# A decoder layer on eight cores: output in two halves, a context turned through four banks, copies and scalings handed to other engines

## The chip, the cores and the metric

The kernel runs on the 8 cores of one Trainium2 chip, cores 0 to 3 on one die and 4 to 7 on the other. All run the same program on their own part of the input. The time is device microseconds of the slowest core, lower is better. Engines are named as in the profile: PE is TensorE's matmul, ACT is ScalarE, DVE is VectorE, POOL is GpSimd, SP is SyncE.

## What is computed

A decoder layer with a norm behind each of three parts: causal self-attention with 32 heads of 16, cross-attention with one head of 512 whose keys and queries are divided by their root mean square, and a feed-forward part whose rows are rounded to 8-bit codes. `x` is (2, 256, 512), the context (2, 512, 512).

```python
x = _layernorm(x + attn(x))
features_n = rmsnorm(ctx, fn_w)
Q = rmsnorm(x @ Wq_w.T + Wq_b, qn_w)
K = rmsnorm(features_n @ Wk_w.T + Wk_b, kn_w)
x = _layernorm(x + softmax(Q @ K.T / sqrt(512)) @ features_n)
...
qg, sg = _dynamic_quant(x_bf16, inv_gate)
inter = silu(quant_gemm(qg, sg, w_gate, s_wgate)) * quant_gemm(qu, su, w_up, s_wup)
qi, si = _dynamic_quant(clip(inter, -10, 10).bf16, inv_inter)
x = _layernorm(x + quant_gemm(qi, si, w_down, s_wdown))
```

## The kernel before

Each core takes 64 of the 512 rows of `x` as its queries, and for them all keys of its batch (256 rows of `x`, 512 of the context). Nothing is exchanged between cores. Rows of 512 are often kept folded: 64 rows by two halves on 128 partitions. Each engine's program is written out by hand in the order it runs, and semaphores (`done[...]`, `loaded[...]`) are the only link between engines; so the order on each engine is fixed, and an instruction whose wait isn't met holds all that stands behind it on its engine.

The stages, with the lines of the profile:

- Loads: SP issues all but two of the loads in one queue (L180 to L196, by the helper at L178): first, small (features and the mask columns), rest, wq, wv, context, and then the weights of later stages. ScalarE issues two of `first`.
- Self-attention: PE makes keys (L210), queries (`by_half`, L319), values (L248 for the first half, L242 from high and low parts for the second). DVE masks the scores and takes their maximum in `mask_scores` (L638); ACT exponentiates in `exps` (L503), eight times. Between them ACT takes squares and norms of the context rows (L521, L490, L491), copies weights of the cross keys rounded to a shorter format (`cross_weights_high`, L494) and copies the second half of the values out of PSUM (L567, which shows as L494).
- Context: POOL scales the context rows (L859), PE turns them in four parts through two banks (`turn_context`, L291), ACT takes the rounded high part (`context_high`) and DVE the rest (`context_low`, L650). PE multiplies high and low parts to cross keys (`cross_keys`, L311, 12 matmuls for each of four groups).
- DVE makes the reciprocals of the softmax sums (L726) and the spread denominators (L727, L734), picks each head's own part (`select_heads`, L663 to L666), multiplies the scaled context by its weights (`weigh_context`, L657), weighs the keys (`weigh_keys`, L673) and sums the keys' squares (`square_sum`, L683). PE mixes probabilities and values (`mix`, L277).
- Cross-attention: PE turns the queries (L414), sums the squares over the features (`key_norms`), makes the scores; DVE scales them (L775), ACT exponentiates.
- Feed-forward: rows are rounded (L799 to L802), turned (L452) and multiplied with gate and up (L460), which POOL has scaled before (L870); DVE multiplies gate, up and sigmoid (L811 to L818); the down product uses weights that POOL has scaled too (L874).
- End: DVE normalises the output (`normalise`, L677, called at L832) and SP stores it (L198).

Between the last stages PE runs trains of matmuls on zeros (`keep_busy`, L206), whose result nobody reads; the constants at line 40 are the lengths of the trains. The banks of PSUM are handed from use to use by hand (L119 to L127).

## Time and profile before

| what | us |
|---|---|
| three timed runs | 87.11, 88.41, 89.57; median 88.41 |
| the profiled execution | 87.65 |
| its span on the slowest core, core 3 | 85.9 |
| spans of all cores | 83.9 to 85.9 |
| busy on core 3 | PE 70.7, DVE 42.4, ACT 32.9, POOL 25.7 |

The span runs from a core's first to its last instruction. The profiled execution's time is 1.75 more than its longest span. Times within the span are counted from its start.

### The profile page before, as it was taken

Reading aid. Unit: us, or ns where it says so; the run is one execution under the profiler, and the core shown is the slowest. Engines: PE = TensorE matmul, PEld = TensorE weight load, DVE = VectorE, ACT = ScalarE, POOL = GpSimd, SP = SyncE. Lnnn points to the kernel's source line nnn. Section 1 sums busy time; section 2 is a strip of 40 time slices with the busy share of each in tenths; the row PEclk is TensorE's granted clock in tenths of the full one; section 3 lists DMA queues with packets and bytes.
Section 4 is the critical chain, followed back from the end, with each engine's and each line's share of the span. In section 5 each row is a group of like instructions: output and inputs, shape, how many; then the busy total and the mean of one; then the engine's idle time right before and its main releaser. Section 6 shows DMA issues by size and latency. Waiting matters only on the chain.

```text
span 85.9 us, 1243 instructions; the slowest of 8 cores (83.9 to 85.9 us)
## 1 busy us (share of the span) xinstructions
PE 70.7 (82%) x437; PEld 47.5 (55%) x437; DVE 42.4 (49%) x134; ACT 32.9 (38%) x95; POOL 25.7 (30%) x35
## 2 busy tenths in 40 slices
PE   0099899799988577999989999979699985997930
PEld 0078686343665354676766686626365963974520
DVE  0023000535955909999974726990314378257330
ACT  2322322277999999723203033035340202211020
POOL 6600000099926940950000008999000000000000
PEclk9999999999999999999999999999999999579999
DMA  0999999899999998999400000000000000000001
GB/s 15 321 192 273 338 332 340 282 347 367 320 363 359 297 132 274 252 115 251 69 8 0 0 0 0 0 0 0 0 0 8 0 0 0 0 0 0 0 0 61
DMA packets 2885, 11.41 MB, mean 133 GB/s; under 512 B 320, under 2 KB 704, under 8 KB 1984
## 3 DMA queue, kind: packets, MB, share of 16 engines
q1 hardware_dynamic: 2592, 10.82, 43.1%
q10 hardware_dynamic: 288, 0.52, 2.6%
q8 instruction: 3, 0.05, 0.3%
q14 instruction: 2, 0.02, 0.0%
HBM read 11.21 MB, written 0.13 MB: 132 GB/s over the span
## 4 chain that ended last, share of the span: by engine, by line
PE 30%; DVE 23%; DMA 19%; ACT 18%; issue 4%; SPq 3%; DVEq 0%; ACTq 0%
DMA ctx_rows_sb<-ctx_rows 19%; ACT probs_sb L503 8%; PE bank L311 7%; PE bank L319 5%; PE bank L206 5%; PE bank L460 4%; SPq L178 3%; DVE fn_hl_sb L650 3%; ACT junk_sb L521 3%; DVE fn_sb L657 3%; PE bank L439 2%; DVE wv_sb L683 2%; DVE probs_t_sb L646 2%; PE bank L341 2%; DVE first_sb L673 2%
## 5 line engine op out<-in xcount | busy, mean ns | idle before, releaser
L311 PE MATMUL bank<-fn_hl_sb,xwk_hl_sb 128*128 128x512 f32 x48 | 13.0, 409 | 0.0
L870 POOL TENSOR_TENSOR gu_sb<-gu_sb,s_gu_rows_sb 128x512 f32<-128x512 f32 x4 | 5.9, 1504 | 14.2 <-DVE x_sb L677 14.2
L311 PEld LDWEIGHTS bank<-fn_hl_sb,xwk_hl_sb 128*128 128x128 f32 x48 | 8.5, 188 | 2.7 <-issue 0.8
L210 PE MATMUL bank<-first_sb 128*128 128x256 f32 x16 | 5.4, 511 | 4.5 <-DMA first_sb<-first 4.5
L856 POOL TENSOR_TENSOR fn_hl_sb<-wv_sb,fn_hl_sb 128x512 fp32r<-128x512 f32 x4 | 5.0, 1277 | 13.6 <-ACT fn_hl_sb L494 13.6
L206 PE MATMUL bank<-zeros_sb 128*128 128x256 bf16 x66 | 8.6, 275 | 0.0
L206 PEld LDWEIGHTS bank<-zeros_sb 128*128 128x128 bf16 x66 | 6.4, 104 | 1.8 <-issue 1.1
L210 PEld LDWEIGHTS bank<-first_sb 128*128 128x128 f32 x16 | 4.2, 270 | 5.3 <-DMA first_sb<-first 4.5
L503 ACT ACTIVATE probs_sb<-probs_sb,neg_max_sb 128x128 f32<-128x128 f32 (+1 forms) x16 | 7.0, 442 | 0.0
L638 DVE CUSTOM_DVE_ANT_0 probs_sb<-bank,small_sb 128x128 f32<-128x128 f32 (+1 forms) x16 | 4.8, 354 | 3.6 <-PE bank L231 3.6
L863 POOL TENSOR_TENSOR xwk_hl_sb<-xwk_sb,xwk_hl_sb 128x512 fp32r<-128x512 f32 x4 | 5.0, 1272 | 3.5 <-ACT xwk_hl_sb L494 3.5
L531 ACT ACTIVATE wv_sb<-bank,small_sb 128x512 f32<-128x512 f32 x4 | 2.7, 686 | 7.2 <-PE bank L311 7.2
L490 ACT ACTIVATE st_sb<-st_sb 128x1 f32<-128x1 f32 x3 | 0.9, 294 | 11.4 <-DVE st_sb L691 11.4
L859 POOL TENSOR_TENSOR fn_sb<-ctx_rows_sb,ctx_rms_sb 128x512 f32<-128x512 f32 x4 | 4.1, 1050 | 2.2 <-ACT ctx_rms_sb L491 2.2
L707 DVE COPY q_rows_sb<-bank 128x128 f32<-128x128 f32 x2 | 0.5, 286 | 7.7 <-PE bank L319 7.7
L231 PE MATMUL bank<-k_t_sb,q_heads_sb 64*128 64x128 f32 (+1 forms) x32 | 3.7, 348 | 0.5 <-issue 0.5
L248 PE MATMUL bank<-wv_sb,first_sb 128*128 128x512 f32 x8 | 4.0, 618 | 0.0
L702 DVE TENSOR_TENSOR x_hl_sb<-first_sb,x_hl_sb 128x128 fp32r<-128x128 f32 x4 | 1.0, 288 | 5.9 <-ACT x_hl_sb L494 5.9
L210 PE MATMUL bank<-first_sb,rest_sb 128*128 128x256 f32 x16 | 3.7, 386 | 0.2 <-DMA rest_sb<-rest 0.2
L673 DVE TENSOR_SCALAR first_sb<-bank,small_sb,qkw_sb 128x512 f32<-128x512 f32 x4 | 3.2, 804 | 1.2 <-ACT wv_sb L531 1.2
L460 PE MATMUL bank<-gu_sb,quant_t_sb 128*64 128x128 f32 x32 | 3.5, 409 | 0.4 <-DVE quant_t_sb L805 0.4
L277 PE MATMUL bank<-probs_t_sb,v_sb 128*64 128x256 f32 (+1 forms) x32 | 3.5, 337 | 0.4 <-DVE probs_t_sb L646 0.3
(154 smaller groups left out, 128.0 us busy)
## 6 DMA issues: line engine op xcount, KB each, us to landing
wq_sb<-wq SPq DMA_DIRECT2D x1, 1024.0 KB, 10.6
wv_sb<-wv SPq DMA_DIRECT2D x1, 1024.0 KB, 13.4
ctx_rows_sb<-ctx_rows SPq DMA_DIRECT2D x1, 1024.0 KB, 15.9
xwk_sb<-xwk SPq DMA_DIRECT2D x1, 1024.0 KB, 19.0
wo_sb<-wo SPq DMA_DIRECT2D x1, 1024.0 KB, 21.9
xwq_sb<-xwq SPq DMA_DIRECT2D x1, 1024.0 KB, 24.7
gu_sb<-w_gate_up SPq DMA_DIRECT2D x1, 1024.0 KB, 29.1
rows_sb<-rows SPq DMA_DIRECT2D x1, 704.0 KB, 20.4
```

Of the source, the lines that this page charges most:

```text
L206: pe.matmul(dst[:, 0:2 * P], zeros[:].to_broadcast([P, P]), zeros[:].to_broadcast([P, 2 * P]), start=True, stop=True)
L210: return pe.matmul(k_bank[c][:, 0:L], w_keys(k, c), x_t(k), start=(k == 0), stop=(k == KC - 1))
L311: ins = pe.matmul(x_bank[f % 2][:], xwk_hl[:, s, k, block(f)], fn_hl[:, m, k], start=(i == 0), stop=(i == len(steps) - 1))
L319: ins = pe.matmul(dst[side(g), 0:F2], stationary, moving[:, half(g)], start=first_one, stop=last_one)
L460: ins = pe.matmul(dst[side(g), 0:I2], quant_t[:, w, b, h], gu[:, 2 * h + b, w * I + g * I2:w * I + (g + 1) * I2], start=(b, h) == (0, 0), ...
L503: ins = act.activation(probs[:, n, place], probs[:, n, place], ACT.Exp, scale=-1.0, bias=neg_max[:, n, kt:kt + 1], accum_out=den[:, n, kt: ...
L638: ins = dve.tensor_tensor_reduce(probs[:, n, place], s_bank[n % 4][:, place], small[:, m], scale=-1.0, scalar=LOWEST, op0=ALU.add, op1=ALU ...
L673: dve.tensor_scalar(kw[:, f], x_bank[f % 2][:], column(XBK + f), qkw[:, f:f + 1], ALU.add, ALU.mult)\
L856: pool.tensor_tensor(wv_hl[:, 1, k], wv[:, k], f32(wv_hl[:, 0, k]), ALU.subtract).then_inc(done["wv_lo"], 1)
L859: pool.tensor_tensor(fn[:, s, :, 0:F2], ctx_rows[:, s].rearrange("p (g f) -> p g f", g=2), ctx_rms[:, s:s + 1].unsqueeze(2).to_broadcast([ ...
L863: pool.tensor_tensor(xwk_hl[:, 1, k], xwk[:, k], f32(xwk_hl[:, 0, k]), ALU.subtract).then_inc(done["xwk_lo"], 1)
L870: pool.tensor_tensor(gu[:, k], gu[:, k], s_gu_rows[:], ALU.mult).then_inc(done["gu_scaled"], 1)
```

## The change

The output is normalised and stored in two halves of 128 columns, the first by SP, the second by ACT. The context is turned through four banks in one go (`ctx_bank`). Both halves of the values are evicted by DVE (`copy_values`), and DVE makes the rounded copies of the third and fourth part of the cross keys' weights. The masks leave `small` and are loaded behind wv. The last key product stands behind the query product. DVE spreads three of the four query parts before the first mask. On DVE the last `weigh_context` stands ahead of the residual sum. On PE the second queries are turned ahead of the first key norms. POOL's scalings wait for the scores and for the turned codes. The trains of zeros change their lengths, and there is one more.

```diff
-SOFTMAX_BUSY, NORM_BUSY, QUANT_BUSY, INNER_BUSY = 8, 22, 6, 14
+SOFTMAX_BUSY, NORM_BUSY, QUANT_BUSY, TURN_BUSY, INNER_BUSY, CODES_BUSY = 8, 25, 10, 2, 14, 8
...
-        t_bank, x_bank, mix_bank, spread_bank = bank[4:6], [bank[7], bank[6]], bank[2:4], bank[0]
+        t_bank, x_bank, mix_bank, spread_bank = bank[4:6], [bank[7], bank[6]], bank[2:4], bank[1]
+
+        ctx_bank = [bank[1], bank[0], bank[7], bank[6]]
...
             load("wv", wv[:], a["wv"])
+            load("masks", masks[:], a["masks"])
             load("ctx", ctx_rows[:], a["ctx_rows"])
...
             sp.wait_ge(done["y"], 1)
-            sp.dma_start(out, y[:]).then_inc(done["stored"], 16)
-            sp.wait_ge(done["stored"], 16)
+            sp.dma_start(out[:, block(0)], y[:, block(0)]).then_inc(done["stored"], 16)
+            sp.wait_ge(done["stored"], 32)
...
                 if d == 0:
                     pe.wait_ge(done["fn"], ST)
-                    pe.wait_ge(done["v_dve"], 1)
-                if d == 1:
-                    pe.wait_ge(done["v_act"], 1)
+                    pe.wait_ge(done["masked"], QUADS - 2)
                 if d >= 2:
-                    pe.wait_ge(done["fn_lo"], d - 1)
+                    pe.wait_ge(done["v_copied"], d - 1)
                 for s in range(ST):
-                    ins = pe.transpose(x_bank[d % 2][:, block(s)], fn[:, s, d // 2, block(d % 2)], ident[:])
+                    ins = pe.transpose(ctx_bank[d][:, block(s)], fn[:, s, d // 2, block(d % 2)], ident[:])
...
-                        pe.wait_ge(done["xwk_hi"], KC)
+                        pe.wait_ge(done["xwk_hi"], 2)
+                        pe.wait_ge(done["xwk_hi_dve"], 2)
...
-            keys(3)
+
+            for k in range(KC - 1):
+                key_product(3, k)
             pe.wait_ge(loaded["wq"], 16)
             for k in range(KC):
                 ins = by_half(q_bank, x_own(k), wq[:, k], k == 0, k == KC - 1)
             ins.then_inc(done["q_summed"], 1)
+            key_product(3, KC - 1).then_inc(done["k_summed"], 1)
...
-            turn_context(0)
-            turn_context(1)
+            for d in range(KC):
+                turn_context(d)
             mix(0)
             turn_probs(2)
             turn_probs(3)
+            pe.wait_ge(done["fn_lo"], 1)
             spread_rden()
-            turn_context(2)
-            turn_context(3)
...
             cross_keys(3, 8, 12)
+            for b in range(BLOCKS):
+                pe.wait_ge(done["xq"], b + 1)
+                pe.transpose(xqt_bank[b][:, 0:P], xq[:, block(b)], ident[:]).then_inc(done["xq_turned"], 1)
             pe.wait_ge(done["ones"], 1)
             key_norms(0)
-            for b in range(BLOCKS):
-                pe.wait_ge(done["xq"], b + 1)
-                pe.transpose(xqt_bank[b][:, 0:P], xq[:, block(b)], ident[:]).then_inc(done["xq_turned"], 1)
...
                 ins.then_inc(done["quant_turned"], 1)
+            keep_busy(TURN_BUSY, busy_bank)
             pe.wait_ge(done["gu_scaled"], KC)
...
-            keep_busy(4, busy_bank)
+            keep_busy(CODES_BUSY, busy_bank)
             pe.wait_ge(done["qi"], 1)
...
             exps(5)
-            act.wait_ge(done["v_summed"], 2)
-            copy(v[:, 1], v_bank[1][:]).then_inc(done["v_act"], 1)
             exps(6)
             exps(7)
-            context_high(0)
-            context_high(1)
+            for d in range(KC - 1):
+                context_high(d)
             turn(2)
-            cross_weights_high(2)
-            cross_weights_high(3)
-            context_high(2)
-            context_high(3)
+            context_high(KC - 1)
             turn(4)
...
             norm_factor(3, eps_out)
+            act.wait_ge(done["y"], BLOCKS)
+            act.dma_start(out[:, block(1)], y[:, block(1)]).then_inc(done["stored"], 16)
...
+            def copy_values(t):
+                dve.wait_ge(done["v_summed"], t + 1)
+                dve.tensor_copy(v[:, t], v_bank[t][:]).then_inc(done["v_copied"], 1)
...
-            spread_queries(0)
+            for c in range(KC - 1):
+                spread_queries(c)
             mask_scores(0)
             mask_scores(1)
-            spread_queries(1)
-            dve.wait_ge(done["v_summed"], 1)
-            dve.tensor_copy(v[:, 0], v_bank[0][:]).then_inc(done["v_dve"], 1)
+            spread_queries(KC - 1)
+            copy_values(0)
             mask_scores(2)
             mask_scores(3)
-            spread_queries(2)
             mask_scores(4)
             mask_scores(5)
-            spread_queries(3)
+            copy_values(1)
...
+            dve.wait_ge(loaded["xwk"], 16)
+            for k in (2, 3):
+                dve.tensor_copy(xwk_hl[:, 0, k], xwk[:, k]).then_inc(done["xwk_hi_dve"], 1)
             dve.wait_ge(done["exp"], QUADS)
...
             context_low(0)
-            context_low(1)
             turn(3)
+            for d in range(1, KC):
+                context_low(d)
...
             square_sum(1)
+            weigh_context(3)
             dve.wait_ge(done["xbo"], 1)
...
             weigh_keys(2)
-            weigh_context(3)
             square_sum(2)
...
-            normalise(y[:], down_bank[:, 0:F2]).then_inc(done["y"], 1)
+            for b in range(BLOCKS):
+                normalise(y[:, block(b)], down_bank[:, block(b)]).then_inc(done["y"], 1)
...
             for k in range(KC):
-                pool.wait_ge(done["xwk_hi"], k + 1)
+                if k < 2:
+                    pool.wait_ge(done["xwk_hi"], k + 1)
+                if k == 1:
+
+                    pool.wait_ge(done["rden"], 1)
+                if k == 2:
+                    pool.wait_ge(done["xwk_hi_dve"], 2)
...
-            pool.wait_ge(done["x2"], BLOCKS)
+            pool.wait_ge(done["sc_summed"], 1)
             pool.wait_ge(loaded["gu"], 16)
...
+            pool.wait_ge(done["quant_t"], 2)
             pool.wait_ge(loaded["down"], 16)
```

How the order of the instructions moves is shown at three places. The first is ScalarE around its last exponentials (`probs_sb`), before and then after; `v_sb` is the values, `fn_hl_sb` the context's high and low parts, `xwk_hl_sb` those of the cross keys' weights, `probs_t_sb` the turned probabilities.

```order
L494 ACTIVATE v_sb<-bank6 128x512
L503 ACTIVATE probs_sb,den_sb<-probs_sb,neg_max_sb 128x128
L503 ACTIVATE probs_sb,den_sb<-probs_sb,neg_max_sb 128x256
L503 ACTIVATE probs_sb,den_sb<-probs_sb,neg_max_sb 128x128
L503 ACTIVATE probs_sb,den_sb<-probs_sb,neg_max_sb 128x256
L494 ACTIVATE fn_hl_sb<-bank7,small_sb 128x512
L494 ACTIVATE fn_hl_sb<-bank6,small_sb 128x512
L494 ACTIVATE probs_t_sb<-bank4 128x384
L494 ACTIVATE xwk_hl_sb<-xwk_sb 128x512 x2
L494 ACTIVATE fn_hl_sb<-bank7,small_sb 128x512
```

```order
L508 ACTIVATE probs_sb,den_sb<-probs_sb,neg_max_sb 128x128
L508 ACTIVATE probs_sb,den_sb<-probs_sb,neg_max_sb 128x256
L508 ACTIVATE probs_sb,den_sb<-probs_sb,neg_max_sb 128x128
L508 ACTIVATE probs_sb,den_sb<-probs_sb,neg_max_sb 128x256
L499 ACTIVATE fn_hl_sb<-bank1,small_sb 128x512
L499 ACTIVATE fn_hl_sb<-bank0,small_sb 128x512
L499 ACTIVATE fn_hl_sb<-bank7,small_sb 128x512
L499 ACTIVATE probs_t_sb<-bank4 128x384
L499 ACTIVATE fn_hl_sb<-bank6,small_sb 128x512
```

The copy of the values and the two copies of weights are gone, and three high parts of the context from three banks follow the exponentials.

The second is PE from the last cross keys (`xwk_hl_sb`) to the scores (`first_sb,xq_t_sb`, where `first_sb` holds the weighed keys by then); `wv_sb,ones_sb` is a sum over the keys' squares, `ident_sb,xq_sb` a turn of the queries.

```order
L311 MATMUL bank6<-fn_hl_sb,xwk_hl_sb 128x512 x4
L319 MATMUL bank1<-wv_sb,ones_sb 64x256 [waits k_acc,ones]
L319 MATMUL bank1<-wv_sb,ones_sb 64x256
L414 MATMUL bank4<-ident_sb,xq_sb 128x128 [waits xq]
L414 MATMUL bank5<-ident_sb,xq_sb 128x128 [waits xq]
L319 MATMUL bank3<-first_sb,xq_t_sb 64x256 [waits kw,xq_t_act]
L319 MATMUL bank3<-first_sb,xq_t_sb 64x256
L319 MATMUL bank3<-first_sb,xq_t_sb 64x256 [waits kw]
L319 MATMUL bank3<-first_sb,xq_t_sb 64x256
L424 MATMUL bank0<-st_sb,both_sb 128x1 [waits q_ss]
```

```order
L313 MATMUL bank6<-fn_hl_sb,xwk_hl_sb 128x512 x4
L416 MATMUL bank4<-ident_sb,xq_sb 128x128 [waits xq]
L416 MATMUL bank5<-ident_sb,xq_sb 128x128 [waits xq]
L321 MATMUL bank1<-wv_sb,ones_sb 64x256 [waits k_acc,ones]
L321 MATMUL bank1<-wv_sb,ones_sb 64x256
L321 MATMUL bank3<-first_sb,xq_t_sb 64x256 [waits kw,xq_t_act]
L321 MATMUL bank3<-first_sb,xq_t_sb 64x256
L321 MATMUL bank3<-first_sb,xq_t_sb 64x256 [waits kw]
L321 MATMUL bank3<-first_sb,xq_t_sb 64x256
L428 MATMUL bank0<-st_sb,both_sb 128x1 [waits q_ss]
```

The two turns of the queries now stand ahead of the sum over the squares.

The third is GpSimd from the low parts of the cross keys' weights to its end; `gu_sb` is gate and up, `down_sb` the down weights.

```order
L863 TENSOR_TENSOR xwk_hl_sb<-xwk_sb,xwk_hl_sb 128x512 [waits xwk_hi] x4
L865 TENSOR_TENSOR xbo_sb<-rows_sb 128x256 [waits loaded_rows]
L870 TENSOR_TENSOR gu_sb<-gu_sb,s_gu_rows_sb 128x512 [waits loaded_s_gu,loaded_gu,x2]
L870 TENSOR_TENSOR gu_sb<-gu_sb,s_gu_rows_sb 128x512 x3
L874 TENSOR_TENSOR down_sb<-down_sb,s_down_rows_sb 128x512 [waits loaded_s_down,loaded_down]
L874 TENSOR_TENSOR down_sb<-down_sb,s_down_rows_sb 128x512
```

```order
L879 TENSOR_TENSOR xwk_hl_sb<-xwk_sb,xwk_hl_sb 128x512 [waits xwk_hi]
L879 TENSOR_TENSOR xwk_hl_sb<-xwk_sb,xwk_hl_sb 128x512 [waits rden,xwk_hi]
L879 TENSOR_TENSOR xwk_hl_sb<-xwk_sb,xwk_hl_sb 128x512 [waits xwk_hi_dve]
L879 TENSOR_TENSOR xwk_hl_sb<-xwk_sb,xwk_hl_sb 128x512
L881 TENSOR_TENSOR xbo_sb<-rows_sb 128x256 [waits loaded_rows]
L886 TENSOR_TENSOR gu_sb<-gu_sb,s_gu_rows_sb 128x512 [waits loaded_s_gu,loaded_gu,sc_summed]
L886 TENSOR_TENSOR gu_sb<-gu_sb,s_gu_rows_sb 128x512 x3
L891 TENSOR_TENSOR down_sb<-down_sb,s_down_rows_sb 128x512 [waits loaded_s_down,loaded_down,quant_t]
L891 TENSOR_TENSOR down_sb<-down_sb,s_down_rows_sb 128x512
```

The second low part waits for the reciprocals, the gate's scaling for the scores and no longer for the first norm, and the down scaling for the turned codes.

## Rows read from the trace of the kernel before

**Rows 1.** Spans and mean granted clock of four of the eight cores

```profile
core 3: 85.9 us, clock 0.980
...
core 5: 84.2 us, clock 1.000
core 6: 85.5 us, clock 0.994
core 7: 85.7 us, clock 0.980
```

**Rows 2.** Page, core 3: granted TensorE clock in 40 equal slices, in tenths

```profile
PEclk9999999999999999999999999999999999579999
```

**Rows 3.** Timeline of PE, core 3: start us, us, instruction, count [idle before, releaser]

```profile
49.68 0.50 PE L341 MATMUL bank<-st_sb,dup_sb 128*128 128x6 f32 x4
...
55.12 1.20 PE L311 MATMUL bank<-fn_hl_sb,xwk_hl_sb 128*128 128x512 f32 x4
56.70 0.65 PE L319 MATMUL bank<-wv_sb,ones_sb 128*64 128x256 f32 x4 [0.38 <-DVE wv_sb L683]
57.28 0.44 PE L414 MATMUL bank<-ident_sb,xq_sb 128*128 128x128 f32 x2
57.98 1.08 PE L319 MATMUL bank<-first_sb,xq_t_sb 128*64 128x256 f32 x8 [0.26 <-ACT xq_t_sb L494]
...
67.01 2.62 PE L206 MATMUL bank<-zeros_sb 128*128 128x256 bf16 x22
...
71.68 0.53 PE L452 MATMUL bank<-ident_b_sb,quant_sb 128*128 128x128 bf16 x4 [0.56 <-DVE quant_sb L800]
72.58 3.51 PE L460 MATMUL bank<-gu_sb,quant_t_sb 128*64 128x128 f32 x32 [0.37 <-DVE quant_t_sb L805]
```

**Rows 4.** Timeline of PE, core 5, the same product

```profile
72.45 1.97 PE L460 MATMUL bank<-gu_sb,quant_t_sb 128*64 128x128 f32 x32 [0.36 <-DVE quant_t_sb L805]
```

**Rows 5.** Chain of waits, core 6: start us, us, what

```profile
4.10 16.74 DMA ctx_rows_sb<-ctx_rows
```

**Rows 6.** Chain of waits, core 3

```profile
30.02 0.48 ACT v_sb L494
...
32.28 0.26 DVE rden_sb L726
...
43.43 0.87 PE bank L277 x8
...
54.86 1.71 DVE wv_sb L683
...
61.01 0.48 DVE scn_sb L775
...
83.18 0.54 DVE y_sb L677
```

**Rows 7.** Timeline of VectorE, core 6, the reciprocal

```profile
33.41 0.25 DVE L726 RECIPROCAL rden_sb<-den_sb 128x16 f32<-128x16 f32 x1 [2.64 <-ACT probs_sb L503]
```

**Rows 8.** Timeline of VectorE, core 3

```profile
47.38 0.68 DVE L683 TENSOR_TENSOR wv_sb<-wv_sb 128x512 f32<-128x512 f32 x1
...
48.43 0.43 DVE L686 BATCH_NORM_STATS2 st_sb<-x_sb 128x6 f32<-128x256 f32 x1
...
51.10 0.61 DVE L677 TENSOR_SCALAR x_sb<-x_sb,st_sb 128x128 f32<-128x128 f32 x2 [0.67 <-ACT st_sb L491]
```

**Rows 9.** Timeline of GpSimd (POOL), core 3

```profile
51.79 5.90 POOL L870 TENSOR_TENSOR gu_sb<-gu_sb,s_gu_rows_sb 128x512 f32<-128x512 f32 x4 [14.22 <-DVE x_sb L677]
57.65 2.49 POOL L874 TENSOR_TENSOR down_sb<-down_sb,s_down_rows_sb 128x512 f32<-128x512 f32 x2
```

**Rows 10.** Timeline of VectorE, core 5

```profile
71.88 0.76 DVE L805 TENSOR_SCALAR quant_t_sb<-bank 128x256 f32<-128x256 bf16 x2
...
74.84 0.29 DVE L815 TENSOR_TENSOR gated_sb<-gated_sb,sig_sb 128x128 f32<-128x128 f32 x1
```

**Rows 11.** DMA issues, core 3: KB, us from issue to landing

```profile
y_rows<-y_sb SPq DMA_DIRECT2D x1, 128.0 KB, 1.7
```

39 lines of the change are left out of this document (20 added, 19 removed).

## The prediction

> **What bounds the kernel now.** The sum starts from the profiled execution, 87.65 us; its slowest core, core 3, spans 85.9, so 1.75 lie around the span. I read the spans of all cores first, because the time is that of the slowest one. They show two kinds of late core [rows 1]. Cores 3 and 7 lost granted clock (0.980 each). Core 6 is nearly as late (85.5) at clock 0.994, and core 5, which lost nothing, ends at 84.2. So a change that only helps cores 3 and 7 moves the time by 0.4, to core 6.
>
> Where the clock went: the row of granted clock by slices [rows 2] has a 5 and a 7 in slices 35 and 36, so near 73 to 77 us, and 9 everywhere else. There the gate-and-up product of the feed-forward part stands. It took 3.51 us on core 3 and 1.97 on core 5 [rows 3, 4] for the same 32 matmuls: the lower level (1.2 GHz) against the upper (2.4). Ahead of it on both cores PE paused more than once; on core 3 the quantised rows were waited for 0.56 and the product's operand 0.37 [rows 3].
>
> Why core 6 is late: its chain of waits begins with the context load, issued at 4.10 and 16.74 long, so landed at 20.84 [rows 5]. From there the chain of core 3 is the same on every core that lands late or early: ScalarE works without a pause through norms and exponentials, among them 0.48 for a copy of the values out of PSUM; VectorE takes over with the reciprocal at 32.28; PE from 43.43; VectorE again around 54.86, a sum of squares that took 1.71; the scores are ready for the softmax at 61.01; the output is written at 83.18 [rows 6].
>
> **The change part by part.**
>
> *ScalarE loses the copy of the values* (and two weight copies behind the exponentials): the order shows the eight exponentials now closing up. The copy is 0.48 of the chain [rows 6], and ScalarE has nothing else to wait for there once the context has landed. Minus 0.48. What is late next is VectorE, which runs its list from the reciprocal on; that list has the same instructions as before, so all of it moves up by 0.48, and PE's mixing at 43.43 with it. PE's own path doesn't take it back: with four banks it turns the context in one go. It has a new wait, for VectorE's first low part, ahead of the spreading of the denominators; behind that stand two mixings and the cross keys. VectorE makes that part right after the reciprocals and needs the spread one only three low parts and a copy later, so PE has those for it.
>
> *VectorE gains the copy of the second half of the values and two casts of 128x512.* The first stands among waits for scores. The casts stand before the reciprocal, where VectorE idles 2.64 on core 6 [rows 7]. The trace has no such cast; a VectorE pass over 128x512 in SBUF with GpSimd idle took 0.68, and 1.71 with GpSimd at work [rows 6, 8]. Two cost 1.36 to 3.42. The idle time is 0.48 shorter after the first item, which leaves 2.16. I take nothing, as 0.68 is the nearer row: GpSimd now stops after one weight difference until the reciprocals are out (bounds 0 and 1.26).
>
> *Masks loaded apart.* The small load is shorter and the rest, the queries' and the values' weights land sooner, but the masks stand ahead of the context load, so the bytes ahead of that load are the same. The query product gets ahead of one key product. All that is waited for before the context lands. Nothing, bounds 0 and +0.45 (one more load ahead of 16.74 us of transfers that fill the engines).
>
> *Weighing of the last context tile moves forward* to a place before the first residual sum. It costs one 0.68 there, by the row of another pass over two such tiles [rows 8]. Before, the statistics were ready at 48.43 plus 0.43, 48.86, and PE came to them at 49.68 [rows 8, 3]. The room of 0.82 holds 0.68. Nothing, up to 0.2 if the room is smaller.
>
> *GpSimd's scaling moves behind the scores*, and PE turns the second queries ahead of the key norms. Before, PE ended its last cross keys at 56.32 (55.12 plus 1.20), waited 0.38 for the sum of squares, did the norms, turned the queries, waited 0.26 for ScalarE's copy and began the scores at 57.98 [rows 3]. After, the sum of squares takes 0.68 and not 1.71 [rows 6, 8] and comes long before; turning takes 0.44 from 56.32, the norms 0.58 (56.70 to 57.28) cover ScalarE's copy, and the scores begin at 57.34. Minus 0.64. Behind GpSimd's new wait for the scores stand its six scalings and nothing else. The first four took 5.90 [rows 9]; begun at 59.8 they end at 65.7, and PE asks for them at 72.58 before and some 1.1 sooner after, so they are hidden with over 5 to spare.
>
> *GpSimd's last scaling now runs under VectorE's work on the gate.* Two operations take 2.49 [rows 9]. They start when the second quantised half is turned, on core 5 at 71.88 plus 0.76, 72.64, and end at 75.13; VectorE's product of two SBUF tiles starts there at 74.84 [rows 10]. The same sum of squares took 1.03 longer beside GpSimd [rows 6, 8, 9], so I let this product wait till 75.13, which is 0.29, less 0.04 that PE's filler matmuls have spare: plus 0.25, bounds 0 and 1.25 (one GpSimd operation).
> The Trainium skill (SBUF — State Buffer, "Who interferes with whom") says that a VectorE instruction with two SBUF inputs and a GpSimd one that reads SBUF share one port, and the second to issue waits for the first to end. The trace agrees (1.71 against 0.68); by that rule the wait would be the same 0.29.
>
> *Filler matmuls.* The trains of zeros grow (22 to 25, 6 to 10, 4 to 8, two new) exactly in the pauses ahead of and behind the gate-and-up product. A train of 22 took 2.62 [rows 3], 0.12 each; each addition (0.24 to 0.48) is no longer than the pause it fills, so on the path they cost nothing (bound +0.2 in all). If the clock then stays at its upper level, cores 3 and 7 get back 3.51 minus 1.97, which is 1.54. Core 6 gets nothing from it.
>
> *Output in halves.* Before: one normalisation of 0.54 [rows 6] and a store that lands 1.7 after its issue [rows 11]. Two normalisations of half the width took 0.61 in another place [rows 8], so the second half is ready 0.07 later, and ScalarE issues it, with nothing queued behind. If half the bytes land in half the time, the end comes 0.8 sooner; if landing is fixed, about 0.15 later. I take plus 0.15, as the row of 1.7 is the nearest, whatever part of it the bytes take: 0.07 for the halves and as much again for the hand-over.
> The Trainium skill (DMA: Bandwidth & Descriptors, "Issuing engines are not separate DMA queues") says that transfers issued from different engines run on the same 16 DMA engines and that a second issuer saves only the time to issue. This speaks against a gain here; no run so far shows two stores at the end.
>
> **Sum.** Core 6: 85.5 - 0.48 - 0.64 + 0.25 + 0.15 = 84.78. Core 3: the same and 1.54 less from 85.9, 83.64. Core 5: 83.48. The latest is core 6, and with 1.75 around it the time is 86.5. That is 1.3% under the profiled execution and 2.2% under the median of the runs shown, 88.41, whose spread (87.11 to 89.57) is what a fall of the clock on an early or on a late core would make.
>
> **Rivals.**
> A. The filler doesn't hold the clock. For it: cores 5 and 3 had the same pauses and only one fell, so chance has a part. Against: the pauses before the product shrink from 0.56 and 0.37 to about 0.1 and 0.2. A fall on core 3 gives 83.64 + 1.54 + 1.75 = 86.9, on the latest core 84.78 + 1.54 + 1.75 = 88.1.
> B. No core lands its context late. The time is then core 5's: 83.48 + 1.75 = 85.2. Before, several cores were late and the change leaves the load where it was.
> C. Slower: the change makes new pauses of PE between 27 and 39 us (PE now reaches the context turn before GpSimd has scaled it, and waits for the first low part before it spreads the denominators). If the clock falls there, the cross keys that follow, on which PE sets the pace, run at the lower level. Its price is at least that of the fall seen, 1.54, and the whole stretch from 43.43 to 52 at half clock would cost 8.6. It decides from the point where the clock falls there and in the old place too on the latest core: 84.78 + 1.54 + 1.54 + 1.75 = 89.6 and up. Against it: PE waits in this stretch before the change too (its second context turn stands behind the copy that ends at 30.50 [rows 6]), and the granted clock shows 9 there [rows 2].
> D. VectorE and GpSimd collide for a whole operation: 84.78 + 1.0 + 1.75 = 87.5. Against: GpSimd's second operation ends 0.3 after VectorE's product would start.
>
> **Chances.** Forecast 0.60 (its own range 85.6 to 87.3), A 0.20, B 0.10, C 0.06, D 0.04. The range 85.0 to 88.0 runs from B, less a little of the store's lower bound, to A on the latest core; C is left out. About 2% is what a measurement of this kernel can tell, 1.77 of 88.41: under 86.64 counts as faster. That takes two thirds of the forecast and B: 0.50. The rest of the forecast, A, D and the nearer part of C are within 2%: 0.46. Slower: 0.04.
>
> **What would show it.** Right: granted clock 9 in all slices on all cores; the gate-and-up product near 1.97 everywhere; the reciprocal about 12.1 after the context landed on core 6's like (0.48 less); scores begun about 1.0 after the last cross keys; VectorE's product of gate and sigmoid starting 0.3 late; the second store landing about 1.7 after ScalarE issued it. Wrong: a fall of the clock anywhere, casts that hold up the reciprocal, a PE that is late at its statistics, a store that ends over 0.3 sooner or later.

## The result, and the profile after

| | before | after |
|---|---|---|
| median of 20 executions, us | 88.31 (87.11 to 89.57) | 86.89 (86.57 to 90.48) |
| ratio after to before, 95% interval | | 0.9912 (0.9886 to 0.9939) |
| the profiled execution, and its longest span | 87.65, 85.9 | 87.41, 85.6 |

The kernel became faster by 0.9% by the ratio and by 1.6% by the medians. The ratio leaves out executions over 1.5% above a kernel's fastest, for the kernel before (over 88.42) mostly ones in which its latest core had lost clock (in its later sets all 33 of them), so it holds little of what the change gains there; cores whose clock lay near 0.84 through a whole execution are left out of everything below.

First the spans and clocks of four cores after, as in [rows 1]:

```profile
core 3: 83.9 us, clock 1.000
...
core 5: 85.6 us, clock 0.997
core 6: 83.7 us, clock 0.998
core 7: 84.7 us, clock 0.989
```

No core of this execution has 0.980 any more. The granted clock by slices on core 5, the slowest, has no dip like the 57 of [rows 2]:

```profile
PEclk9999999999999999999999999999999999999998
```

The timeline of PE on core 5 (start, us, instruction, count, idle before), with the rows that answer to [rows 3, 4]:

```profile
57.18 1.20 PE L313 MATMUL bank<-fn_hl_sb,xwk_hl_sb 128*128 128x512 f32 x4
58.22 0.38 PE L416 MATMUL bank<-ident_sb,xq_sb 128*128 128x128 f32 x2
58.53 0.65 PE L321 MATMUL bank<-wv_sb,ones_sb 128*64 128x256 f32 x4
59.01 1.03 PE L321 MATMUL bank<-first_sb,xq_t_sb 128*64 128x256 f32 x8
...
71.27 1.28 PE L209 MATMUL bank<-zeros_sb 128*128 128x256 bf16 x10
72.66 0.53 PE L456 MATMUL bank<-ident_b_sb,quant_sb 128*128 128x128 bf16 x4
73.02 0.38 PE L209 MATMUL bank<-zeros_sb 128*128 128x256 bf16 x2
73.55 1.97 PE L465 MATMUL bank<-gu_sb,quant_t_sb 128*64 128x128 f32 x32
```

The waits of 0.38 and 0.26 between the cross keys and the scores are gone, and so are those of 0.56 and 0.37 ahead of the gate-and-up product, which takes 1.97 on all eight cores. The starts of the scores and of the last cross keys lie 1.83 apart; they lay 2.86 apart before (57.98 less 55.12).

VectorE on the same core, with the rows that answer to [rows 7, 8, 10] and to the output of [rows 6]:

```profile
32.30 0.75 DVE L734 CAST xwk_hl_sb<-xwk_sb 128x512 fp32r<-128x512 f32 x2
34.22 0.25 DVE L736 RECIPROCAL rden_sb<-den_sb 128x16 f32<-128x16 f32 x1 [1.16 <-ACT probs_sb L508]
...
38.22 1.22 DVE L745 TENSOR_TENSOR own_rden_sb<-bank,small_sb 128x1024 f32<-128x1024 f32 x1
39.47 0.42 DVE L670 TENSOR_TENSOR own_sums_sb<-bank,own_rden_sb 128x256 f32<-128x256 f32 x1
...
75.95 0.57 DVE L824 TENSOR_TENSOR gated_sb<-gated_sb,sig_sb 128x128 f32<-128x128 f32 x1
...
82.88 0.73 DVE L684 TENSOR_SCALAR y_sb<-bank,st_sb 128x128 f32<-128x128 f32 x2 [0.67 <-ACT st_sb L496]
```

The casts leave 1.16 of idle time ahead of the reciprocal. The product of gate and sigmoid takes 0.57 where it took 0.29 [rows 10]. GpSimd's last two operations, the second line here, run from 73.81 to 76.36, beside it:

```profile
61.89 4.94 POOL L886 TENSOR_TENSOR gu_sb<-gu_sb,s_gu_rows_sb 128x512 f32<-128x512 f32 x4 [22.08 <-PE bank L321]
73.81 2.55 POOL L891 TENSOR_TENSOR down_sb<-down_sb,s_down_rows_sb 128x512 f32<-128x512 f32 x2 [6.98 <-DVE quant_t_sb L814]
```

An instruction of VectorE just ahead, a normalisation off the path, is held up by far more. On core 5, before and then after:

```profile
72.80 0.41 DVE L677 TENSOR_SCALAR x_sb<-z_sb,st_sb 128x256 f32<-128x256 f32 x1
```

```profile
73.90 1.34 DVE L684 TENSOR_SCALAR x_sb<-z_sb,st_sb 128x256 f32<-128x256 f32 x1
```

It takes 1.33 to 1.34 on all eight cores, and 0.41 again in a kernel below (x9, core 3) in which GpSimd's scaling is over by then. Before, VectorE stood idle for 0.83 behind it, waiting for ScalarE, and that idle time hides the hold-up: VectorE's next instruction starts 1.61 after the start of the gate-and-up product, against 1.59 before.

DMA issues on core 5 (KB, us from issue to landing); each half of the output lands 1.6 after its issue, against 1.7 for the whole [rows 11]:

```profile
masks_sb<-masks SPq DMA_DIRECT2D x1, 192.0 KB, 13.9
...
y_rows<-y_sb SPq DMA_DIRECT2D x1, 64.0 KB, 1.6
y_rows<-y_sb ACTq DMA_DIRECT2D x1, 64.0 KB, 1.6
```

**By stages.** Differences between starts in the timelines, the usual value of the eight cores (they agree within 0.15, but for the two fallen cores before and one more in the first stage):

| stretch | before | after | forecast of the difference | measured |
|---|---|---|---|---|
| first square of the context rows to the reciprocal | 12.55 | 12.06 | -0.48 | -0.49 |
| to the last mixing | 11.15 | 11.28 | 0 | +0.13 |
| to the scaled scores | 17.57 | 16.48 | -0.64 | -1.09 |
| to the gate-and-up product | 11.56 | 11.56 | 0 | 0 |
| to the output's normalisation | 9.05 | 9.33 | +0.25 | +0.28 |
| to the end | 2.70 | 2.72 | +0.15 | +0.02 |
| sum | 64.58 | 63.43 | -0.72 | -1.15 |
| start of that first square, mean of eight cores | 19.96 | 20.97 | 0 | +1.01 |

So the work from the context on gained more than forecast, and the context work began later, which had been forecast not to happen.

**Over all executions.** Every execution lists span and clock of each core, so two more readings are to be had, steadier than one profile. One is the mean span of the cores that kept their clock (over 0.985), whose mean by execution scatters by only 0.13 to 0.14. The other is the latest core, which is the time less 1.80 (the usual difference between the time and the longest span). A core "fell" where its clock was 0.955 to 0.982.

| kernel | executions with no core left out | mean span, cores that kept the clock | latest of these | latest core | cores that fell |
|---|---|---|---|---|---|
| before, all its runs | 62 | 84.73 | 85.33 | 86.29 | 113 of 544 |
| after | 19 | 84.40 | 85.13 | 85.16 | 2 of 158 |

The latest core was a fallen one in 46 of the 62. Of the 1.13 that the latest core gained, 0.93 is by this reckoning the falls (86.29 less 85.33, against 85.16 less 85.13), and 0.20 the cores that keep their clock.

### The profile page after: what moved, and what is told of

It reads as the page before. It is cut to its first block, busy times and chain, and to the rows that moved or that the text cites. A ratio compares the mean times of both kernels' runs of the same rounds, so it can differ in the third digit from the quotient of the medians.

```text
span 85.6 us, 1276 instructions; the slowest of 8 cores (83.7 to 85.6 us)
## 1 busy us (share of the span) xinstructions
PE 69.8 (82%) x450; PEld 48.2 (56%) x450; DVE 43.2 (51%) x138; ACT 31.3 (37%) x92; POOL 24.9 (29%) x35
## 4 chain that ended last, share of the span: by engine, by line
PE 45%; DVE 20%; ACT 20%; DMA 8%; issue 4%; DVEq 1%; ACTq 0%
PE bank L213 12%; PE bank L321 10%; PE bank L313 9%; ACT probs_sb L508 8%; DMA first_sb<-first 8%; PE bank L209 3%; ACT junk_sb L526 3%; ACT fn_hl_sb L499 2%; DVE fn_hl_sb L657 2%; PE bank L465 2%; PE bank L443 2%; PE bank L343 2%; DVE fn_sb L664 2%; DVE own_rden_sb L745 1%; DVE own_sums_sb L670 1%
## 5 line engine op out<-in xcount | busy, mean ns | idle before, releaser
L213 PE MATMUL bank<-first_sb 128*128 128x256 f32 x16 | 6.7, 607 | 7.5 <-DMA first_sb<-first 7.5
L886 POOL TENSOR_TENSOR gu_sb<-gu_sb,s_gu_rows_sb 128x512 f32<-128x512 f32 x4 | 4.9, 1266 | 22.1 <-PE bank L321 22.1
L209 PE MATMUL bank<-zeros_sb 128*128 128x256 bf16 x79 | 10.2, 274 | 0.0
L213 PEld LDWEIGHTS bank<-first_sb 128*128 128x128 f32 x16 | 5.1, 324 | 8.7 <-DMA first_sb<-first 7.5
L209 PEld LDWEIGHTS bank<-zeros_sb 128*128 128x128 bf16 x79 | 7.6, 103 | 1.8 <-issue 0.9
L641 DVE CUSTOM_DVE_ANT_0 probs_sb<-bank,masks_sb 128x128 f32<-128x128 f32 (+1 forms) x16 | 4.8, 355 | 1.9 <-PE bank L234 1.9
L499 ACT ACTIVATE k_t_sb<-bank,small_sb 128x256 f32<-128x256 f32 x4 | 1.8, 472 | 9.2 <-PE bank L213 9.2
L891 POOL TENSOR_TENSOR down_sb<-down_sb,s_down_rows_sb 128x512 f32<-128x512 f32 x2 | 2.6, 1296 | 7.0 <-DVE quant_t_sb L814 7.0
L280 PEld LDWEIGHTS bank<-probs_t_sb,v_sb 128*64 128x64 f32 x32 | 2.2, 136 | 3.2 <-DVE attn_sb L673 2.3
```

The costliest lines, as they stand in the source:

```text
L209: pe.matmul(dst[:, 0:2 * P], zeros[:].to_broadcast([P, P]), zeros[:].to_broadcast([P, 2 * P]), start=True, stop=True)
L213: return pe.matmul(k_bank[c][:, 0:L], w_keys(k, c), x_t(k), start=(k == 0), stop=(k == KC - 1))
L280: ins = pe.matmul(sums, v[:, k, n * QROWS:(n + 1) * QROWS], probs_t[:, n % 4, k * 2 * P:(k + 2) * P if k == 0 else 3 * P], start=(k == 0), ...
L499: return act.activation(dst, src, ACT.Identity, **kw)
L641: ins = dve.tensor_tensor_reduce(probs[:, n, place], s_bank[n % 4][:, place], masks[:, place], scale=-1.0, scalar=LOWEST, op0=ALU.add, op1 ...
L886: pool.tensor_tensor(gu[:, k], gu[:, k], s_gu_rows[:], ALU.mult).then_inc(done["gu_scaled"], 1)
```

## Experiments

Theories. L: the context work begins later because the masks are a load of their own. K: it begins later because the moved last key product holds ScalarE up. F: the trains of zeros keep the clock, and that is most of the gain. Rivals stand in the expectations. Diffs are against the kernel after, where nothing else is said.

**The masks back in `small`** (x1, and r2 in another set).

```diff
+        masks = small[:, MASK:SMALL]
...
-            load("masks", masks[:], a["masks"])
```

> The changed kernel with the masks back in the small load; all else as changed. Theory (the 192 KB of masks were moved from the slow start of the load queue, where they cost nothing, to a place in the full queue ahead of the context): ScalarE's first context square starts about 0.8 earlier on cores that wait for the context (mean near 20.0 where the changed kernel's is 20.8), everything behind keeps its distance, and the time is 0.6 to 0.9 under the changed kernel's 86.9, so near 86.1, ratio to the kernel before near 0.98. Rival (the context landed late by chance in that execution): the square starts as in the changed kernel and the time is the same within 0.3.

86.03 (85.99 to 86.22), ratio 0.9805 (0.9681 to 0.9929); start of the first square 20.25, mean span of the cores that keep the clock 83.65, where the kernel after had 84.40 in another set. What is left of this difference side by side is shown below.

**The masks apart, alone, on the kernel before.**

```diff
-MASK = DELTA + HALF
...
+            load("masks", masks[:], a["masks"])
```

> The kernel before with nothing but the masks' load apart, behind the values' weights. Theory (place of the bytes): first context square at 20.7 to 20.9 in the mean of the cores, not 20.0, and the time 0.6 to 0.9 over the kernel before. Rival (chance): no difference in either.

88.04, ratio 1.0054 (0.9989 to 1.0119); mean span 85.12, which is 0.39 over the kernel before. Theory L holds, but for less than the 1.01 of the profiles. Two cores of its profiled execution also lost clock in a new place, at the turn of the context, with the context still turned through two banks; one is core 5 (clock 0.970):

```profile
PEclk9999999999999995699999999999999999999995
```

**The masks' load in other places**: behind `small` (x3), and out of SP's queue, on ScalarE behind its two first loads.

```diff
-            load("masks", masks[:], a["masks"])
...
+            act.dma_start(masks[:], a["masks"]).then_inc(loaded["masks"], 16)
```

> The changed kernel with the masks' load kept apart but standing right behind the small load, ahead of the rest. Theory (place of the bytes decides): the first context square starts as with the masks in the small load, near 20.0, time near 86.1 to 86.3. Rival (a load of its own costs the queue time wherever it stands): the square starts near 20.7 and the time stays near 86.9.

> The changed kernel with the masks issued by ScalarE behind its two first loads, so out of SP's queue. Theory 1, what counts is what stands ahead of the context in SP's queue: the first square starts at a mean of 20.1 to 20.4, ratio to before 0.975 to 0.982. Theory 2, the 16 DMA engines serve both queues and it does not matter who issues: mean start 20.8 to 21.0 as in the changed kernel, ratio about 0.991; the first loads may land some tenths later as well, which would show as a later first matmul.

Mean spans 83.94 and 84.05, so 0.29 and 0.40 over the masks in `small`: neither place helps. Behind `small` the time was 86.73, ratio 0.9874 (0.9761 to 0.9987); on ScalarE's queue three of its four executions took 86.07 to 86.75. That it doesn't matter which queue holds the load agrees with the Trainium skill (DMA: Bandwidth & Descriptors, "Issuing engines are not separate DMA queues").

**What of the load costs**: with the masks in `small`, an unused load in the masks' place of 128 rows of 64 B, or of 16 rows; and, a third variant, the masks' load doubled to 384 KB.

```diff
+            load("extra", extra[:], a["extra"])
...
+            load("extra", extra[0:16], a["extra"])
...
-        masks = sb("masks", [3 * P])
+        masks = sb("masks", [6 * P])
```

> The changed kernel with the masks in the small load and, behind the values' weights where the masks stood, an additional load of 64 bytes a row (8 KB) that nobody uses. Theory (what costs is the masks' bytes ahead of the context): first context square near 20.1 in the mean, time near 86.0. Rival (a load of its own costs whatever its size): near 20.7, time near 86.7.

> The changed kernel with the masks' load twice as wide (384 KB for 192; the second half is zeros that nobody uses), in the same place. Theory (the masks' bytes ahead of the context, at some 330 GB/s): first context square 0.5 to 0.7 later than as changed, near 21.4 in the mean, time near 87.5. Rival (a load of its own costs whatever its size): square and time as changed, 20.8 and 86.9.

> The changed kernel with the masks back in small, and behind the values' weights an unused load of 16 rows of 64 B (1 KB; the one of 8 KB had 128 rows). Theory 1, a load in the full queue has a price of its own: the first square of the context rows starts at a mean of about 20.9, as with 128 rows (20.97), ratio to before about 0.997. Theory 2, the price is paid for each row: an eighth of it is left, mean start about 20.3 as with the masks in small alone (20.25), ratio about 0.981.

128 rows: 87.28, ratio 0.9981 (0.9949 to 1.0013), mean span 84.48. Double masks: 88.04, ratio 1.0113 (1.0058 to 1.0168), mean span 84.88. 16 rows: the 24 cores that kept their clock have a mean span of 83.55; the one execution with no core left out took 86.92. The price isn't one for a load whatever it holds, since 16 rows cost nothing. Bytes have a price too: 192 KB more in the same 128 rows put the mean span 0.48 over the first 84.40 of the kernel after, and 0.92 over the 83.96 that it has in the set below.

**The same loads on one chip.** Since the starts above came from different chips, the kernel after and the three that matter ran again, one after another on one chip.

> The changed kernel once more, beside three variants on the same chip. The reading is the mean span of the cores that keep their clock, over all executions: it was 84.40 for the changed kernel, 84.75 for the kernel before, and 84.0 for two variants whose loads are the changed kernel's own (old trains of zeros; last key product back in place). Theory 1, the load phase is set by the loads alone: 84.0 to 84.1 here, and the first measurement had something of its own (its chip). Theory 2, this very program has it: 84.4 again; then what differs between it and the variant with the old trains, which loads the same, has to be looked for.

> The changed kernel with the masks back in small, once more. Theory 1, the masks as a load of their own cost 0.3 to 0.4: mean span of the cores that keep their clock 83.65 as in the first measurement, and the changed kernel beside it at 84.0. Theory 2, they cost 0.7 to 0.8: 83.65 and 84.4. A mean of 84.0 here would say that the load's price is nothing and the first difference was the chip's.

> Masks in small and the unused load of 128 rows of 64 B behind the values' weights, once more. Theory 1, a load of its own costs whatever its bytes: mean span of the cores that keep their clock as the changed kernel's beside it, 0.3 to 0.8 over that with the masks in small. Theory 2, bytes: within 0.1 of that with the masks in small. First measurement, on another chip than those of the masks in small: 84.47.

> The same with 16 rows of 64 B. Theory 1, the price is one for each row (a row is a packet): 83.6 to 83.75, as with the masks in small. Theory 2, one for each load: as with 128 rows. First measurement, on another chip: 83.55.

| | time, ratio (interval) | mean span, cores that keep the clock | over masks in `small` |
|---|---|---|---|
| r2, masks in `small` | 86.12, 0.9842 (0.9772 to 0.9912) | 83.65 | |
| r4, and 16 rows of 64 B | 86.05, 0.984 (0.9761 to 0.992) | 83.65 | 0.00 |
| r1, kernel after | 86.6, 0.9897 (0.9827 to 0.9968) | 83.96 | 0.31 |
| r3, and 128 rows of 64 B | 87.28, 0.9972 (0.9915 to 1.0028) | 84.47 | 0.82 |

Packets on core 0 of r2, then of r4, r1 and r3:

```profile
DMA packets 3029, 11.41 MB, mean 137 GB/s; under 512 B 336, under 2 KB 848, under 8 KB 2128
```

```profile
DMA packets 3061, 11.41 MB, mean 138 GB/s; under 512 B 368, under 2 KB 880, under 8 KB 2160
```

```profile
DMA packets 3173, 11.41 MB, mean 137 GB/s; under 512 B 352, under 2 KB 1120, under 8 KB 2272
```

```profile
DMA packets 3173, 11.42 MB, mean 134 GB/s; under 512 B 480, under 2 KB 992, under 8 KB 2272
```

With 32 more packets nothing is lost. With 144 more, 0.31 is lost when they carry the masks (128 rows of 1.5 KB, at the same bytes in all) and 0.82 when they carry 8 KB in 128 rows of 64 B. So neither the number of loads, nor that of packets, nor the bytes sets the price by itself; a load of many short rows was the dearest. Whether the price grows row by row isn't shown: an eighth of 0.82 would be 0.10, and with four executions of each kernel r4 and r2 are told apart to about that.

The price isn't SP's time for issuing one more load either. In r4 SP issues the context load at 4.60 (mean of the eight cores of the profiled execution), in r2 at 3.92, and yet it lands at 20.15 and 20.10. With the masks on ScalarE's queue it is issued at 3.91 and lands at 20.65. By this the price is paid in the transfers and not in the issuing; why short rows are dear isn't shown.

The masks apart cost 0.31 here, 0.39 on the kernel before. The Trainium skill (DMA: Bandwidth & Descriptors, "Rules for kernel authors") says to gather small transfers into one, as under 64 KB most of what one pays is overhead; the 8 KB load agrees, with 0.82, while the 1 KB load cost nothing that shows. The kernel after itself stands 0.44 earlier here than in its first 20 executions (83.96, 84.40), with all stretches of the stage table the same; what made the first ones start later is not settled.

**The key product back in its place.**

```diff
-            for k in range(KC - 1):
-                key_product(3, k)
+            keys(3)
...
-            key_product(3, KC - 1).then_inc(done["k_summed"], 1)
```

> The changed kernel with all four key products back ahead of the query product, masks still apart. Theory 1, the moved key product holds ScalarE up only on a core whose first loads land late (core 5 of the changed kernel): the mean start of the first square falls by 0.1 to 0.3 from 20.97, no core has ScalarE waiting for the last keys ahead of its squares, and the time is 0.2 to 0.6 lower than the changed kernel's 86.89. Rival, the context load alone sets that start: mean 20.9 to 21.0, time 86.9.

Mean span of the 18 cores that kept the clock 84.03, that of the kernel after in r1 83.96; its one execution with no core left out took 86.41. The chain of the kernel after, core 5, had made K plausible:

```profile
7.47 9.70 PE bank L213 x30
17.17 1.88 PE bank L321 x16
19.05 0.64 PE bank L213 x2
19.71 0.47 ACT k_t_sb L499
20.19 2.08 ACT fn_hl_sb L499 x4
22.27 0.62 ACT junk_sb L526 x2
```

There the last key product (19.05) stands behind the query product, and ScalarE's squares (22.27) behind its result, so the wait is real on a core whose first load lands as late as 7.42: the context had landed at 21.7 there, about 0.5 before the squares began. With the product back, a core whose first matmul began at 6.74 still began its squares at 21.49, then waiting 2.26 for the context itself. Theory K falls as an explanation of the mean.

**The old trains of zeros in the kernel after, and the new ones alone in the kernel before.**

```diff
-SOFTMAX_BUSY, NORM_BUSY, QUANT_BUSY, TURN_BUSY, INNER_BUSY, CODES_BUSY = 8, 25, 10, 2, 14, 8
+SOFTMAX_BUSY, NORM_BUSY, QUANT_BUSY, TURN_BUSY, INNER_BUSY, CODES_BUSY = 8, 22, 6, 0, 14, 4
```

> The changed kernel with the old lengths of the trains of zeros (22, 6, none, 4). Theory (the longer trains hold the clock): one or more cores show the gate-and-up product near 3.4 instead of 1.97 and a granted clock of 0.98, and the runs spread up to 1.5 over the changed kernel's; the median 0.3 to 1.0 higher. Rival (the falls were chance or ended for another reason, as PE now pauses less ahead): 1.97 on all cores and the same time.

> The kernel before with the new lengths of the trains of zeros alone. Over all executions of the kernel before, 84 of 392 cores had a clock of 0.98 or less, and the latest core was one of these in 33 of 43 executions; without them the latest core would have been at 85.30 on average and not 86.32. Theory 1, the trains prevent the fall and that is most of the change's gain: hardly a core falls (under 3%), the latest core is at 85.2 to 85.5, the time 87.0 to 87.3, ratio to before 0.985 to 0.990. Theory 2, the trains matter little in the time (the variant with the old trains had the time of the changed kernel): ratio 0.995 to 1.0, with falls as often as before. The mean span of the cores that keep their clock stays at 84.7 in both.

With the old trains 3 of 32 cores fell. One of them, on PE (timeline):

```profile
70.77 0.53 PE L456 MATMUL bank<-ident_b_sb,quant_sb 128*128 128x128 bf16 x4 [0.56 <-DVE quant_sb L809]
71.67 3.27 PE L465 MATMUL bank<-gu_sb,quant_t_sb 128*64 128x128 f32 x32 [0.36 <-DVE quant_t_sb L814]
```

The time was 86.74, ratio 0.989 (0.9776 to 1.0005), not apart from the kernel after; the latest core was at 85.04, the latest that kept its clock at 84.67. Three falls in 32 are also fewer than the kernel before has (113 in 544), so something else in the change may keep the clock too; four executions don't show it. The kernel before with the new trains, its core 5:

```profile
72.24 0.53 PE L452 MATMUL bank<-ident_b_sb,quant_sb 128*128 128x128 bf16 x4
72.61 0.38 PE L206 MATMUL bank<-zeros_sb 128*128 128x256 bf16 x2
73.13 1.97 PE L461 MATMUL bank<-gu_sb,quant_t_sb 128*64 128x128 f32 x32
```

No pause, and 1.97. Over its ten executions 5 of 80 cores fell (113 of 544 without the trains), the latest core was at 85.49 (86.29), the mean of those that keep the clock stayed at 84.74 (84.73), and all times lie between 86.78 and 87.65, median 87.29, where the kernel before had 87.96 on the same chip and up to 89.43. The time is theory F's, though the ratio of 0.9971 (0.9927 to 1.0015) is its rival's number, for the reason given with the result, and the falls are more than the 3% that the theory allowed. It is the falls that set the time of the kernel before, and the trains alone take most of them away: 0.80 of the latest core's 1.13 (0.71 against the kernel before on the same chip, 86.20). Four of the five that are left have a clock of 0.967 to 0.970, as core 5 of x2 had, and not the 0.980 of the falls at the gate-and-up product; where they fell isn't shown, as the one profiled execution has none.

**The stretch ahead of the scores**: the norms back ahead of the queries' turn (one execution); and GpSimd's scaling back beside VectorE's sums.

```diff
-            pool.wait_ge(done["sc_summed"], 1)
+            pool.wait_ge(done["x2"], BLOCKS)
```

> The changed kernel with the first sum over the squares back ahead of the turn of the queries on PE. Theory (the sum hides ScalarE's copy): the stretch from the last mixing to the scaled scores grows from 16.48 by 0.2 to 0.5 and takes back that part of the gain of 1.09; the rest of the gain came from the weighing and GpSimd's scaling that left the sum of squares. Rival (the order on PE gives nothing): 16.48 as changed.

> The changed kernel with GpSimd's scaling of the gate weights back to where the first norm releases it, beside VectorE's last square sum and norms. With the norms ahead of the queries' turn the stretch from the end of mixing to the scaled scores was 17.11 instead of 16.48, so 0.46 of the 1.09 that it lost are still to be placed. Theory 1, they are GpSimd's scaling beside VectorE: the stretch is 16.8 to 17.1 and the square sum takes about 1.7 instead of 0.68. Theory 2, they are the last weighing of the context, which has moved ahead: 16.48 stays. Time 0.3 to 0.5 later than the changed kernel by theory 1 (ratio about 0.994), the same by theory 2.

With the norms first, on PE of core 0:

```profile
56.38 1.20 PE L313 MATMUL bank<-fn_hl_sb,xwk_hl_sb 128*128 128x512 f32 x4
57.51 0.65 PE L321 MATMUL bank<-wv_sb,ones_sb 128*64 128x256 f32 x4
58.10 0.44 PE L418 MATMUL bank<-ident_sb,xq_sb 128*128 128x128 f32 x2
58.79 1.08 PE L321 MATMUL bank<-first_sb,xq_t_sb 128*64 128x256 f32 x8 [0.26 <-ACT xq_t_sb L499]
```

The wait of 0.26 for ScalarE's copy is back, and the stretch is 17.11: the order on PE is worth 0.63. The wait of 0.38 for the square sum [rows 3] stays away, which is most of the other 0.46. With GpSimd's scaling early, VectorE and GpSimd on core 0:

```profile
53.89 1.53 DVE L690 TENSOR_TENSOR wv_sb<-wv_sb 128x512 f32<-128x512 f32 x1
```

```profile
52.35 5.44 POOL L886 TENSOR_TENSOR gu_sb<-gu_sb,s_gu_rows_sb 128x512 f32<-128x512 f32 x4 [14.02 <-DVE x_sb L684]
```

The square sum takes 1.53 beside GpSimd instead of 0.68, and yet the stretch is 16.48 (ratio 0.9909, 0.9863 to 0.9955; mean span 84.01). It ends at 55.42, and PE asks for it only at 56.98, behind the queries' turn. So the scaling's new place is worth nothing in this kernel; by what is left, the 0.46 come from the last weighing of the context, which now stands ahead. That is argued and not shown, as it was not tried alone.

**Four parts altered together**: masks in `small`, key product in place, the down scaling not waiting for the turned codes, and the last low part of the context behind the denominators' own parts.

```diff
-            for d in range(1, KC):
+            for d in range(1, KC - 1):
                 context_low(d)
...
+            context_low(KC - 1)
...
-            pool.wait_ge(done["quant_t"], 2)
```

> The changed kernel with four parts altered: masks back in the small load, the last key product back ahead of the query product, GpSimd's down scaling not waiting for the turned codes, and VectorE's last low part behind the spread denominators. Theory: the first context square starts near 20.1 in the mean of the cores (20.97 as changed), the stretch from the reciprocal to the last mixing falls from 11.28 to 11.15, the one from the gate-and-up product to the output's normalisation from 9.33 to 9.06, so some 0.4 under the kernel with the masks in the small load (86.03): 85.6, ratio to the kernel before 0.970 to 0.980. Rival (the down scaling only moves its collision, or the key product's place matters the other way): 86.0 or more, with the longer stretch named by the profile.

85.87 (85.76 to 86.39), ratio 0.9856 (0.9823 to 0.9889); mean span 83.30, which is 0.35 under the masks in `small` alone. The time lies between the 85.6 expected and the rival's 86.0. On core 3, VectorE's product and GpSimd's scaling:

```profile
74.73 0.29 DVE L821 TENSOR_TENSOR gated_sb<-gated_sb,sig_sb 128x128 f32<-128x128 f32 x1
```

```profile
65.58 2.49 POOL L887 TENSOR_TENSOR down_sb<-down_sb,s_down_rows_sb 128x512 f32<-128x512 f32 x2
```

The scaling is over at 68.07 and the product back at 0.29, so the stretch from the gate-and-up product to the output is 9.06; the one from the reciprocal to the last mixing is 11.15 again.

**The kernel before, once more.**

> The kernel before, once more, for the spread of the load phase. If the mean start of the first square over eight cores is a steady reading, it is 19.8 to 20.2 again (19.96 in the first profile); if it moves by more than 0.4 between executions, the differences of 0.3 to 1.0 between the kernels' single profiles cannot be read from it and only the timed ratios stand. The number of cores whose gate-and-up product takes about 3.4 instead of 1.97 may be 0 to 3.

The start of the first square was 20.19 on average (19.96): steady to some 0.2, too little to read 0.3 from one pair of profiles; hence the spans over all executions. One core's gate-and-up product took 3.63 in it.

## Why the prediction was right, and where not

The time forecast, 86.5, is near what came (86.89, and 86.6 in the second set), but the gain was put larger than it measured, 2.2% under the median against a ratio of 0.9912. The profiled execution's own gain was 0.24, where 1.15 was forecast. The stages behind the context's landing gained 1.15 together, where 0.72 was forecast; most of it was lost ahead of them.

- **The step that failed is the masks loaded apart, "Nothing, bounds 0 and +0.45".** It reasoned that the bytes ahead of the context stay the same. They do, but 144 more packets stand ahead, and the context work begins later: 0.31 and 0.39 in the pairs that isolate it, near the upper bound that was left unused. With the masks back in `small` the ratio is 0.9842, beside 0.9897 with them apart. In the first measurement it was more: the mean span fell by 0.33 where the stages gained 1.15, so the context work began some 0.8 later; 0.44 of that did not repeat.
- **The values' copy off ScalarE**: -0.48 forecast, -0.49 measured. The casts hide: they take 0.75 here and leave 1.16 to spare; that end of the bounds was the right one.
- **Queries' turn and GpSimd's scaling, -0.64**: the direction was right, the size was 1.09. Busy times of PE were added for the cross keys and the turn, but PE's instructions overlap: the turn starts 1.04 after the last cross keys and not 1.20, the norms 0.31 later and not 0.44. For the norms the old step to the turn was taken, 0.58, where the step to the scores is 0.48. These differences make 0.39. The part of GpSimd in it was wrong: y2 shows that its new place is worth nothing.
- **Reciprocal to mixing, 0**: +0.13. VectorE's last two low parts now stand ahead of the denominators' own parts (38.22) and no longer behind them, and the head sums have to wait for the end of these at 39.44; x9 put the last low part behind, and the 0.13 went.
- **The down scaling, +0.25**: +0.28, and with the wait taken away 9.06. The row of the square sum carried over. The Trainium skill (SBUF — State Buffer, "Who interferes with whom") says that a VectorE instruction with two SBUF inputs contends with a GpSimd one that reads SBUF; the trace agrees, 0.57 against 0.29. Rival D, a collision of a whole operation, did not come on the path. Off the path it nearly did: the normalisation of `x_sb` was held up by 0.93 (1.34 against 0.41), and only the idle time behind it hid that.
- **Output in halves, +0.15**: +0.02. Half the bytes took 0.1 off the landing (1.6 against 1.7), the two normalisations end 0.19 later than the one (0.73 against 0.54), and the hand-over to ScalarE costs nothing (the second half is ready at 83.61 and issued at 83.64).
- **Trains of zeros**: the mechanism was right, 1.97 on all cores, and rival A did not come in the profile. Their size in the time was put at 0.4, from core 3 to core 6 of one profile, and the rest of the falls into the spread. Over 62 executions the falls cost the latest core 0.96, and the whole change takes 0.93 of that away, the trains alone (y1) 0.7 to 0.8. This is the largest gain, and the ratio shows little of it.
- **The latest core**: 84.78 forecast; 85.13 for the latest that kept its clock in the first measurement, 84.77 in the second. The second agreement is luck, errors that cancel: 0.45 too little in the scores' stretch and 0.13 too much for the store, against 0.13 left out in the mixing and 0.3 to 0.4 for the masks.
- **Rival C** (a fall in the mixing) did not come in the profile of the kernel after, but it did where the context comes later still. With the double masks 9 of 32 cores fell, and the three of the profiled execution fell there. PE waits longer ahead of the context's turn, and the clock drops behind it, as on core 0:

```profile
PEclk9999999999999965999999999999999999999998
```

```profile
30.77 3.58 PE L292 MATMUL bank<-ident_sb,fn_sb 128*128 128x128 f32 x16 [1.95 <-POOL fn_sb L869]
```

Its price was 0.3 to 0.4 in the stretch to the last mixing (11.57 to 11.68 on the three cores), less than the 1.54 supposed. PE's new order isn't needed for it: in x2, the kernel before with the masks apart, two of eight cores fell in the same place, at a price of 0.15 to 0.28 (11.31 and 11.43 against 11.16). So the four banks aren't needed for such a fall; with two banks it appeared once the context came later (none in the kernel before's own profile).

## What to carry to other kernels

On eight cores the time is the latest core's, so ask in how many executions each cause makes a core the latest, and read the spans and clocks of all executions beside the one profile: an effect that hits one core in five can set three quarters of the times. A load that is split off, at the same bytes, can still delay what stands behind it where the DMA engines are full (on core 5 of the kernel after their busy share is 8 to 9 tenths from 6 to 42 us); a small load of many short rows can cost more than a larger one, so gather such loads. On a pipelined engine take a step from start to start, never as the sum of busy times (here 1.04 and not 1.20).

## What was not expected of the hardware

- An unused load of 128 rows of 64 B (8 KB) ahead of 1 MB loads made the cores end 0.82 later, in both of its sets (84.48 and 84.47, against 83.65 without it); 16 such rows nothing; 128 rows of 1.5 KB apart from their neighbours 0.31 to 0.39 at the same bytes.
- A normalisation of 128x256 on VectorE, which reads one tile from SBUF and scalars for its rows, took 1.34 beside GpSimd and 0.41 without it; so not only an instruction with two SBUF tiles is held up.
- Two casts of 128x512 took 0.75 together on VectorE when GpSimd had stopped (32.30, core 5), and 2.31 on a core where GpSimd was at work (double masks, core 0); the idle time before the reciprocal hid both.
- The same program's cores ended 0.44 earlier in one set of executions than in another, all of it ahead of the first square. The kernel before stayed within 0.16 in five sets (84.67 to 84.83).
